# Second layer's attention: the normalisation statistics at other beats, and the product of the context on GpSimd in place of VectorE

## The chip, the core and the metric

The kernel is one launch on one core of a Trainium2 chip. The metric is device time in microseconds, lower is better. TensorE (PE) multiplies matrices, ScalarE (ACT) takes exponentials, VectorE (DVE) reduces and adds, GpSimd (POOL) does elementwise work in SBUF, and SyncE (SP) issues the DMAs. Each engine runs its own instructions in the order in which they were written and waits on semaphores for the others.

## The reference, cut to what matters

Two transformer layers with adaptive layer norm run over x of shape (8, 512, 128): attention and a mixture of experts, then attention with a distance bias and a spiking feed-forward. The change touches only the attention of the second layer, for each of 8 batches of 512 tokens, with 16 heads of 8 columns:

```
h = layernorm(x) * (1 + ca) + sa
qkv = h @ W_qkv + b_qkv
scores = q k^T / sqrt(8) + slope_h * min(s - t, 0)
y = softmax(scores) v                      # per head
x = x + ga * (y @ W_proj + b_proj)
```

## The kernel before

Each of the two attention layers is one phase, `attention_phase`, and `causal` is true for layer 0. In layer 1 (`causal` false) a batch `n` is 32 beats, `BPB`. Four heads make a group `G`, and a group takes 8 beats. Beat numbers below are those within a batch, `at`, from 0 to 31. All engines' programs are written out by loops over the same beats, but each engine goes through its own list at its own pace, held only by semaphores.

In a beat the following happens, with the lines of the profile:

- TensorE first makes the raw scores of which the row maximum is taken, 14 beats ahead of their use (`max_score`, L681, into the banks `at_Mb`). Two slots of `at_Mb` alternate, so the scores of beat b wait until VectorE has reduced those of beat b - 2.
- VectorE reduces them (`reduce_max`, L944, `mx`), one instruction per beat.
- TensorE then makes two tiles of keys by queries (`key_score`, L718, into three slots of `at_Sb`), ScalarE takes their exponentials (`exp`, L872, into `at_E`). A slot is free again when ScalarE has read it.
- On every second beat GpSimd multiplies the diagonal blocks of a finished key tile by a table (`diagonal`, L1048). TensorE multiplies the tiles by the values (`values`, L766), at the offsets in `CHUNKS`: the first tile's pieces 4 beats after GpSimd's turn in the program, the others' 3 beats or more.
- Once in a group, GpSimd turns the maxima into shifts (`group_shifts`, L490 to L493, at beats 2, 10, 18, 26), TensorE transposes them (`max_T`, L662, at beats 4, 12, 20, 28), and ScalarE copies the group's output (`read_O`, L900) and the shifts (`shift_rows`, L857) out of PSUM.

Work of other batches is spread among these beats. For batch n + 2: VectorE's statistics (`front_stats`, L358, four instructions) and aggregation (`front_aggregate`, L366 four times, L369 and L370), GpSimd's power and normalisation (`front_powers` L376 at beat 20, `front_normalise` L383 at beat 21), and TensorE's transposes at beat 24. For batch n - 1, whose attention is finished: SP gathers denominators and outputs from `Oev`, VectorE takes reciprocals at beat 10 (`finish_recip`, L304), SP writes them to DRAM and spreads them over partitions (`finish_spread`, L312, L315, into `denB`), VectorE multiplies (`finish_context`, L323, `ctxT`) at beat 20, and at beat 22 TensorE projects the result into the next slot of `at_Mb` (`out_proj`, L343) and VectorE adds it to x (L350). GpSimd scales the projection's weights at beat 25 (L331 to L335). On an engine the group's own work of a beat comes before these extra steps; on VectorE the reduction and the addition of L350 come first.

VectorE runs front statistics in batches 0 to 5 (for batches 2 to 7) and the context's product in batches 1 to 7 of this phase. In batches 6 and 7 VectorE has the statistics of the next phase instead, at beats 12 and 16, and 2 and 6.

Of the kernel before, what the change touches and what calls it, by code (L numbers as in the profile page):

```python
# [22 lines left out]
NBATCH, SEQ, D = 8, 512, 128  # L23
# [489 lines left out]
def attention_phase(nc, dram, sb, layer):  # L513

    causal = layer == 0
# [3 lines left out]
    with ExitStack() as ctx:  # L519
# [18 lines left out]
        s = sb["attention"] = sb["at"][layer]  # L538
        ex, spk = sb["ex"], sb["sp"]
# [4 lines left out]
        last_b = NBATCH - 1  # L544
# [390 lines left out]
        @block.vector  # L935
        def _(v):
            def reduce_max(G, t):
                n = m_slot[("max", G, t)]
                v.wait_ge(s["m_fill"], n + 1)
                if t == 0 and G >= 2:  # L940
                    v.wait_ge(s["nmx"], G - 1)
                src = Mb[:, 2 * (n % 2):2 * (n % 2) + 2, :]
                if not causal:
                    v.tensor_reduce(mx[:, G % 2, :, t % 2, t // 2], src, AX.X, ALU.max).then_inc(s["m_read"], 1)  # L944
                elif t < 4:
                    qt = 3 - t // 2
                    v.tensor_reduce(mx[:, G % 2, :, t % 2, qt], src[:, :, 0:(qt + 1) * P], AX.X, ALU.max)\  # L947
                     .then_inc(s["m_read"], 1)
                else:
                    qt = 5 - t  # L950
                    v.tensor_reduce(mx[:, G % 2, :, :, qt],  # L951
                                    src[:, :, 0:2 * (qt + 1) * P].rearrange("p c (a w) -> p c a w", a=2),
                                    AX.X, ALU.max).then_inc(s["m_read"], 1)

            def add_out(b):
                n = m_slot[("out", b)]
                v.wait_ge(s["m_fill"], n + 1)
                finish_add(v, sb, s, b, Mb[:, 2 * (n % 2), :])
                v.wait_ge(s["xup"], b + 1)
                v.sem_inc(s["m_read"], 1)  # L960

            for beat in range(START, END):
                if m_of(beat) is not None:
                    reduce_max(*m_of(beat))
                if out_of(beat) is not None:
                    add_out(out_of(beat))
                n, at = divmod(beat, BPB)
                if causal and beat == -4:
                    v.wait_ge(sb["x1"], 16)
                    front_stats(v, sb, s, 1)  # L970
                    front_aggregate(v, sb, s, 1)
                if at == LN_AT - 7 and 2 <= n + 2 <= last_b:
                    if causal and n == 0:
                        v.wait_ge(sb["x_rest"], 16)
                    front_stats(v, sb, s, n + 2)
                if at == LN_AT - 6 and 2 <= n + 2 <= last_b:
                    front_aggregate(v, sb, s, n + 2)
                if causal and (n, at) == (4, 3):
                    v.wait_ge(sb["experts_loaded"], 48)
                    v.tensor_scalar(sb["hi"]["w1"][:], sb["w_raw"]["w1"][:], 1.0, None, ALU.mult).then_inc(ex["hi1"], 1)  # L980
                if causal and (n, at) == (4, 15):
                    v.wait_ge(ex["hi1"], 1)
                    v.tensor_tensor(sb["lo"]["w1"][:], sb["w_raw"]["w1"][:], sb["hi"]["w1"][:].bitcast(F32), ALU.subtract)\
                     .then_inc(ex["lo1"], 1)
                if causal and (n, at) == (5, 3):
                    v.wait_ge(ex["hi3"], 1)
                    v.tensor_tensor(sb["lo"]["w3"][:], sb["w_raw"]["w3"][:], sb["hi"]["w3"][:].bitcast(F32), ALU.subtract)
                if causal and (n, at) == (6, 10):
                    expert_stats(v, sb, ex, 0)
                if causal and (n, at) == (6, 14):  # L990
                    v.wait_ge(s["s_fill"], s_slot[("ln", last_b)] + 1)
                    expert_normalise(v, sb, ex, 0)
                if causal and (n, at) == (6, 23):
                    v.wait_ge(s["s_read"], s_slot[("elog", 0)] + 1)
                    route_shift(v, sb, ex, 0, sb["route"]["raw"][:])
                if causal and (n, at) == (7, 3):
                    route_softmax(v, sb, ex, 0)
                if causal and (n, at) == (7, 5):
                    route_top(v, sb, ex, 0)
                if causal and (n, at) == (7, 7):  # L1000
                    route_weights(v, sb, ex, 0)
                if not causal and (n, at) == (6, 12):
                    v.wait_ge(s["norm"], NBATCH)
                    spike_stats(v, sb, spk, 0)
                if not causal and (n, at) == (6, 16):
                    v.wait_ge(s["s_fill"], s_slot[("ln", last_b)] + 1)
                    spike_normalise(v, sb, spk, 0)
                if not causal and (n, at) == (7, 2):
                    spike_stats(v, sb, spk, 1)
                if not causal and (n, at) == (7, 6):  # L1010
                    v.wait_ge(s["s_fill"], s_slot[("sln", 0)] + 1)
                    spike_normalise(v, sb, spk, 1)
                if at == RECIP_AT and 1 <= n <= last_b:
                    finish_recip(v, sb, s, n - 1)
                if not causal and (n, at) == (1, CTX_AT):
                    v.wait_ge(ex["xup"], NBATCH)
                if at == CTX_AT and 1 <= n <= last_b:
                    finish_context(v, sb, s, n - 1)

        @block.gpsimd  # L1020
        def _(p):
# [16 lines left out]
            def decayed(n):  # L1038

                scaled_values(p, sb, s, n, s_slot[("v", n)] + 1)  # L1040
# [22 lines left out]
            for beat in range(START, END + 2):  # L1063
                if beat >= 2 and (beat - 2) % 2 == 0:
                    G, t = divmod(beat - 2, BPG)
                    if G < ALLG:
                        diagonal(G, t // 2)
                n, at = divmod(beat, BPB)
                G, off = divmod(beat + LEAD - BPG, BPG)
                if off == 0 and 0 <= G < ALLG:  # L1070
                    shifts(G)
                if causal and beat == -3:
                    front_powers(p, sb, s, 1)
                    normalise(1)
                if not causal and beat == 0:
                    xb = sb["x"][:, last_b * SEQ:]
                    p.wait_ge(ex["t1"], NBATCH)
                    p.tensor_tensor(xb, xb, sb["ctxT"][:], ALU.add).then_inc(ex["xup"], 1)
                if EARLY.get(beat) in ("q", "k"):
                    split(EARLY[beat], 1)  # L1080
                if at == LN_AT - 4 and 2 <= n + 2 <= last_b:
                    front_powers(p, sb, s, n + 2)
                if at == LN_AT - 3 and 2 <= n + 2 <= last_b:
                    normalise(n + 2)
                if at == Q_AT + (2 if causal else 1) and FIRST <= n + 2 <= last_b:
                    split("q", n + 2)
                if not causal and at == K_AT + 1 and FIRST <= n + 2 <= last_b:
                    split("k", n + 2)
                if causal and at == 3 and FIRST <= n + 1 <= last_b:
                    split("k", n + 1)  # L1090
                if not causal and (n, at) in ((6, 13), (7, 3)):
                    spike_powers(p, sb, spk, n - 6)
                if causal and (n, at) == (6, 6):
                    p.memset(sb["hs"][:, :, 1, :], 0.0).then_inc(ex["zero"], 1)
                if causal and (n, at) == (6, 12):
                    expert_powers(p, sb, ex, 0)
                if causal and (n, at) == (6, 18):
                    p.wait_ge(s["s_read"], s_slot[("eln", 0)] + 1)
                    expert_split(p, sb, ex, 0, sb["h_hi0"][:], sb["h_lo0"][:])
                if not causal and at == V_AT + 1 and 1 <= n + 1 <= last_b:  # L1100
                    decayed(n + 1)
                if at == WEIGHTS_AT % BPB and 0 <= n - WEIGHTS_AT // BPB <= last_b:
                    if n == WEIGHTS_AT // BPB:
                        p.wait_ge(sb["gates_ready" if causal else "gates_late"], 16)
                    finish_weights(p, sb, s, layer, n - WEIGHTS_AT // BPB)
# [989 lines left out]
```

## Time and profile before

| | |
|---|---|
| median of 3 runs | 1036.01 us (1034.02 to 1037.21) |
| profiled execution: its time, its span | 1032.57 us, 1030.8 us |
| granted TensorE clock, mean of the span | 0.983 |
| busy share of the span | PE 90%, ACT 73%, DVE 76%, POOL 52% |
| second layer's attention | about 587 to 958 us of the span |

The time of an execution is that of the whole launch; the span runs from the first to the last profiled instruction. Busy shares are averages over phases of different kinds, and a matmul's end is modelled. A row of a timeline gives the start in us from the span's start, the us that it covers, the engine, the line, the operation, its output and inputs with their shapes, the number of instructions merged in it, and in brackets the idle time of the engine before it with what ended that.

### The profile page before, as it was taken

To read this page: it belongs to the slowest core of one execution; us is meant where nothing else is said; L and a number is where in the kernel's file an instruction comes from. 1 tells how busy PE (TensorE), PEld (TensorE's weight loads), DVE (VectorE), ACT (ScalarE), POOL (GpSimd) and SP (SyncE) were. 2 spreads that over 40 slices of the span, in tenths; PEclk is the share of its full clock that TensorE was granted. 3 is DMA by queue.
4 is the path that set the end of the run, shared out by engine and by line. 5 is a ranking of instruction groups with operands and counts; after the bars stand their busy time and mean duration, and the time that the engine had idled before them with its cause. 6 is when DMAs were issued, how large, how long until landed. Compare 5 with 4: busy or idle time off the path is not lost. (4 is left out here: it accounts for less than half of the span.)

```text
span 1030.8 us, 23002 instructions
## 1 busy us (share of the span) xinstructions
PE 926.3 (90%) x8664; PEld 512.4 (50%) x8664; DVE 782.6 (76%) x1326; ACT 749.8 (73%) x1380; POOL 535.5 (52%) x748
## 2 busy tenths in 40 slices
PE   5789899889888999999999799899999999889896
PEld 3234343334436888888888533333333333333575
DVE  4778878877855776767877678879798898894476
ACT  2488888778786566676655489788888898889663
POOL 4376766677541111332112078676777868566343
PEclk9699999999999999999999999999999999999998
DMA  7323432222105532335223021111202021100011
GB/s 178 104 73 115 136 94 78 60 76 61 40 26 141 160 92 58 109 94 154 77 78 109 7 84 33 56 37 51 75 14 76 12 87 33 56 14 14 24 32 52
DMA packets 63598, 73.91 MB, mean 72 GB/s; under 512 B 14136, under 2 KB 46008, under 8 KB 63104
## 3 DMA queue, kind: packets, MB, share of 16 engines
q1 hardware_dynamic: 62336, 69.23, 23.5%
q10 hardware_dynamic: 1152, 3.21, 1.0%
q8 instruction: 69, 1.13, 0.5%
q14 instruction: 41, 0.34, 0.1%
HBM read 39.24 MB, written 2.77 MB: 41 GB/s over the span
## 5 line engine op out<-in xcount | busy, mean ns | idle before, releaser
L872 ACT ACTIVATE at_E<-at_Sb 128x512 f32<-128x512 f32 x832 | 442.1, 598 | 78.2 <-PE at_Sb L718 72.4
L944 DVE TENSOR_REDUCE mx<-at_Mb 128x2 f32<-128x1024 f32 x242 | 281.6, 1216 | 41.3 <-PE at_Mb L681 40.1
L718 PE MATMUL at_Sb<-QP,KP 64*128 64x512 bf16 (+3 forms) x1024 | 195.9, 341 | 16.3 <-ACT full_k L419 7.1
L766 PE MATMUL at_Ob<-at_E,VP 128*32 128x256 f32 (+2 forms) x2816 | 204.7, 371 | 1.9 <-POOL at_E L1048 0.6
L1048 POOL TENSOR_TENSOR at_E<-at_E,factor 128x512 f32<-128x512 f32 x128 | 162.4, 1273 | 75.2 <-ACT at_E L872 65.2
L681 PE MATMUL at_Mb<-KP,QP 62*128 62x512 bf16 x996 | 169.4, 348 | 17.3 <-DVE mx L944 16.1
L947 DVE TENSOR_REDUCE mx<-at_Mb 128x2 f32<-128x768 f32 (+1 forms) x128 | 136.7, 1085 | 52.0 <-PE at_Mb L681 51.0
L1059 POOL TENSOR_SCALAR_AFFINE_SELECT at_E<-at_E 128x512 f32<-128x512 f32 x128 | 79.8, 644 | 72.4 <-ACT at_E L872 72.4
L718 PEld LDWEIGHTS at_Sb<-QP,KP 64*128 64x128 bf16 x1024 | 72.9, 95 | 75.6 <-ACT at_E L872 31.4
L681 PEld LDWEIGHTS at_Mb<-KP,QP 62*128 62x128 bf16 x996 | 51.1, 95 | 103.5 <-issue 49.1
L766 PEld LDWEIGHTS at_Ob<-at_E,VP 128*32 128x32 f32 x2816 | 58.3, 108 | 88.6 <-issue 66.6
L1498 DVE TENSOR_TENSOR ex_hh<-ex_R,ex_th 128x512 f32<-128x512 f32 x88 | 64.6, 734 | 49.4 <-ACT ex_th L1435 48.7
L1435 ACT ACTIVATE ex_th<-ex_z 128x512 f32<-128x512 f32 x88 | 55.6, 631 | 63.5 <-DVE ex_z L1488 62.1
L1488 DVE SCALAR_TENSOR_TENSOR ex_z<-ex_Ab,columns,ex_up 128x512 f32<-128x512 f32 (+1 forms) x104 | 77.6, 746 | 29.2 <-ACT ex_up L1420 26.1
L1603 PEld LDWEIGHTS ex_Yb<-ex_w,ex_hh 128*128 128x128 f32 x704 | 91.1, 191 | 14.3 <-DVE ex_hh L1498 7.9
L1603 PE MATMUL ex_Yb<-ex_w,ex_hh 128*128 128x128 f32 x704 | 93.7, 276 | 3.7 <-DVE ex_hh L1498 3.6
L1420 ACT ACTIVATE ex_up<-ex_Bb,columns 128x512 f32<-128x512 f32 x96 | 65.2, 679 | 22.8 <-PE ex_Bb L1587 21.1
L1178 POOL TENSOR_TENSOR ex_rstd<-ex_ve,mhalf 128x4 f32<-128x4 f32 x8 | 8.2, 1020 | 128.0 <-DVE ex_ve L1172 128.0
L766 PE MATMUL at_Ob<-at_E,VD 128*32 128x128 f32 (+1 forms) x1024 | 60.6, 332 | 0.0
L951 DVE TENSOR_REDUCE mx<-at_Mb 128x4 f32<-128x1024 f32 x64 | 58.9, 949 | 1.9 <-PE at_Mb L681 1.7
L1585 PE MATMUL ex_Ab<-ex_h_hi,ex_w_hi 128*128 128x512 f32 x104 | 50.3, 483 | 3.0 <-PEq L519 1.3
L900 ACT ACTIVATE Oev<-at_Ob 128x512 f32<-128x512 f32 x64 | 38.2, 597 | 7.3 <-PE at_Ob L766 7.3
(212 smaller groups left out, 1443.0 us busy)
## 6 DMA issues: line engine op xcount, KB each, us to landing
QP<-q SPq DMA_DIRECT2D x96, 128.0 KB, 2.4
KP<-k SPq DMA_DIRECT2D x91, 128.0 KB, 2.4
ex_R<-rw_dram SPq DMA_DIRECT2D x32, 256.0 KB, 3.4
ctxN<-Oev SPq DMA_DIRECT2D x16, 256.0 KB, 2.5
denB<-rdram SPq DMA_DIRECT2D x64, 64.0 KB
ex_R<-rw_dram SPq DMA_DIRECT2D x16, 224.0 KB, 3.7
ex_R<-rw_dram SPq DMA_DIRECT2D x16, 192.0 KB, 3.5
ex_R<-rw_dram SPq DMA_DIRECT2D x16, 160.0 KB, 3.2
```

Source lines behind the costliest of these rows:

```text
L681: return pe.matmul(out[:, c, at:at + width], QP[p0:p0 + ROWS_M, b % 2, hp, qt * P:(qt + 1) * P], KP[p0:p0 + ROWS_M, b % 2, hp, 0:width], s ...
L718: return pe.matmul(out[:, at:at + SEQ - q0], KP[p0:p0 + ROWS_H, b % 2, 2 * g + a, kt * P:(kt + 1) * P], QP[p0:p0 + ROWS_H, b % 2, 2 * g + ...
L766: last = pe.matmul(Ob[VW * i:VW * (i + 1), 0, q0:q1], weights_of(b, G, kt, i, q0), moving, start=(kt == 0 and q0 == 0), stop=False, skip_g ...
L872: nc.scalar.activation(dst, src, ACT.Exp).then_inc(s["s_read"], 1)
L944: v.tensor_reduce(mx[:, G % 2, :, t % 2, t // 2], src, AX.X, ALU.max).then_inc(s["m_read"], 1)
L947: v.tensor_reduce(mx[:, G % 2, :, t % 2, qt], src[:, :, 0:(qt + 1) * P], AX.X, ALU.max)\
L1048: p.tensor_tensor(blocks, blocks, factor[:, GROUP * g:GROUP * (g + 1), :], ALU.mult)\
L1059: last = p.affine_select(out=blocks, in_=blocks, compare_op=ALU.is_ge, fill=0.0, base=0, pattern=[[0, GROUP], [1, P]], channel_multiplier=-1)
L1420: nc.scalar.activation(up3[:, q, :], Bb[:, q, :], ACT.Identity, bias=b3[:, j:j + 1]).then_inc(s["u3"], 1)
L1488: v.scalar_tensor_tensor(z[0:rows, q, :], Ab[0:rows, q, :], b1[0:rows, j:j + 1], up3[0:rows, q, :], ALU.add, ALU.mult).then_inc(s["z"], 1)
L1498: v.tensor_tensor(hh[:, r % 2, :], R[:, r % RING, :], th[:, r % 2, :], ALU.mult)\
L1603: last = pe.matmul(Yb[:, 0, t * P:(t + 1) * P], hidden[:, t * P:(t + 1) * P], w2[:, j, :], start=(j == 0 and t == 0), stop=(j == N - 1), s ...
```

## The change

In layer 1 VectorE's statistics move from beat 17 to beat 13 and the aggregation from beat 18 to beat 16. The context's product moves from VectorE at beat 20 to GpSimd at beat 18, where it stands behind that beat's diagonal product and shifts. VectorE's one wait for `ex["xup"]` goes: GpSimd itself did that work, earlier in its own order. Layer 0 stays as it is, and so does the product of the last batch, which VectorE does in the next phase.

```diff
@@ vector @@
-                if at == LN_AT - 7 and 2 <= n + 2 <= last_b:
+                if at == (LN_AT - 7 if causal else 13) and 2 <= n + 2 <= last_b:
                     if causal and n == 0:
                         v.wait_ge(sb["x_rest"], 16)
                     front_stats(v, sb, s, n + 2)
-                if at == LN_AT - 6 and 2 <= n + 2 <= last_b:
+                if at == (LN_AT - 6 if causal else 16) and 2 <= n + 2 <= last_b:
                     front_aggregate(v, sb, s, n + 2)
@@
-                if not causal and (n, at) == (1, CTX_AT):
-                    v.wait_ge(ex["xup"], NBATCH)
-                if at == CTX_AT and 1 <= n <= last_b:
+                if causal and at == CTX_AT and 1 <= n <= last_b:
                     finish_context(v, sb, s, n - 1)
@@ gpsimd @@
+                if not causal and at == CTX_AT - 2 and 1 <= n <= last_b:
+                    finish_context(p, sb, s, n - 1)
```

In layer 1 `LN_AT` is 24 and `CTX_AT` is 20.

## Rows read from the trace of the kernel before

**Rows 1.** Waits of TensorE in the phase: engine, line, what for: us, times, longest.

```profile
PE at_Mb L681 <- DVE mx L944: 16.1, 29, 1.6
```

**Rows 2.** VectorE's timeline, beat 15 of batch 2, then beats 15 to 22 of batch 3.

```profile
706.30 3.49 DVE L944 TENSOR_REDUCE mx<-at_Mb 128x2 f32<-128x1024 f32 x3 [0.62 <-PE at_Mb L681]
...
752.36 3.49 DVE L944 TENSOR_REDUCE mx<-at_Mb 128x2 f32<-128x1024 f32 x3 [0.24 <-PE at_Mb L681]
755.77 0.86 DVE L358 BATCH_NORM_STATS2 st<-x 128x6 f32<-128x128 f32 x4
756.54 1.21 DVE L944 TENSOR_REDUCE mx<-at_Mb 128x2 f32<-128x1024 f32 x1
757.67 0.37 DVE L366 BATCH_NORM_AGGREGATE mv<-st 128x2 f32<-128x6 f32 x4
758.07 0.17 DVE L369 TENSOR_SCALAR nmean<-mv 128x4 f32<-128x4 f32 x1
...
758.22 2.35 DVE L944 TENSOR_REDUCE mx<-at_Mb 128x2 f32<-128x1024 f32 x2
760.49 0.68 DVE L323 TENSOR_TENSOR ctxT<-ctxN,denB 128x512 f32<-128x512 f32 x1
761.09 2.35 DVE L944 TENSOR_REDUCE mx<-at_Mb 128x2 f32<-128x1024 f32 x2
```

**Rows 3.** TensorE's and ScalarE's timeline, beats 13 to 23 of batch 3, in part.

```profile
749.97 2.02 ACT L872 ACTIVATE at_E<-at_Sb 128x512 f32<-128x512 f32 x4
...
751.93 0.39 PE L681 MATMUL at_Mb<-KP,QP 62*128 62x512 bf16 x2
...
756.37 0.39 PE L681 MATMUL at_Mb<-KP,QP 62*128 62x512 bf16 x2
...
757.81 0.39 PE L681 MATMUL at_Mb<-KP,QP 62*128 62x512 bf16 x2 [0.27 <-DVE mx L944]
...
758.45 1.08 ACT L872 ACTIVATE at_E<-at_Sb 128x512 f32<-128x512 f32 x2 [0.36 <-PE at_Sb L718]
...
760.14 2.22 ACT L872 ACTIVATE at_E<-at_Sb 128x512 f32<-128x512 f32 x4
...
762.36 1.16 PE L343 MATMUL at_Mb<-wog,ctxT 128*128 128x128 f32 x8
...
763.49 0.39 PE L681 MATMUL at_Mb<-KP,QP 62*128 62x512 bf16 x2
```

**Rows 4.** Timeline of batch 1, beats 18 to 21, three engines, in part.

```profile
661.30 1.27 POOL L1048 TENSOR_TENSOR at_E<-at_E,factor 128x512 f32<-128x512 f32 x1 [0.94 <-PE at_Sb L718]
...
663.53 1.27 POOL L1048 TENSOR_TENSOR at_E<-at_E,factor 128x512 f32<-128x512 f32 x1
663.55 1.27 DVE L369 TENSOR_SCALAR nmean<-mv 128x4 f32<-128x4 f32 x1
...
666.08 0.39 PE L681 MATMUL at_Mb<-KP,QP 62*128 62x512 bf16 x2 [1.58 <-DVE mx L944]
```

**Rows 5.** Stretches: length, busy us (x) of five engines, granted clock, DMA share, GB/s.

```profile
667.14:670.56 3.42, 3.35 (x30) 1.74 (x31) 2.91 (x4) 1.75 (x4) 2.55 (x3) 0.50 0.01 1
...
661.25:709.71 48.46, 44.77 (x476) 16.86 (x476) 41.11 (x47) 40.02 (x78) 34.80 (x43) 0.96 0.16 45
```

**Rows 6.** GpSimd's timeline, diagonal products of beats 18, 20 and 24 of batch 3.

```profile
755.95 1.27 POOL L1048 TENSOR_TENSOR at_E<-at_E,factor 128x512 f32<-128x512 f32 x1 [0.95 <-PE at_Sb L718]
...
758.17 1.27 POOL L1048 TENSOR_TENSOR at_E<-at_E,factor 128x512 f32<-128x512 f32 x1
...
765.29 1.27 POOL L1048 TENSOR_TENSOR at_E<-at_E,factor 128x512 f32<-128x512 f32 x1 [1.28 <-ACT at_E L872]
```

**Rows 7.** SP's issues of the spread in batches 5 and 7, and the product behind it.

```profile
846.52 2.81 SPq L315 DMA_DIRECT2D denB<-rdram  x4
...
935.91 2.81 SPq L315 DMA_DIRECT2D denB<-rdram  x4
...
940.56 0.69 DVE L323 TENSOR_TENSOR ctxT<-ctxN,denB 128x512 f32<-128x512 f32 x1 [1.46 <-DMA denB<-rdram]
```

## The prediction

> **What bounds the kernel now.** I read the waits of each engine first, then the timelines of VectorE, TensorE and ScalarE through one batch, then the stretches. TensorE is the pace of most of this phase, and the largest thing that it waits for is VectorE's reduction: 16.1 us in 29 places [rows 1]. That is a ceiling on what any relief of VectorE can return, since TensorE's other work and ScalarE's exponentials stay.
>
> Where in a batch does it wait? In batch 3, VectorE idles 0.24 us in front of beat 15 and then not at all up to beat 22 [rows 2]: eight reductions, the statistics, the aggregation and the product stand in one queue. TensorE's scores start 1.27 us after the start of the reduction two beats earlier: the reduction of beat 18 starts at 756.54 [rows 2], the scores of beat 20 at 757.81, with 0.27 us of waiting [rows 3]; that of beat 21 starts at 761.09 [rows 2], and the projection, which takes the next slot, at 762.36 [rows 3]. So beats 20 to 23 go at VectorE's pace.
>
> Batch 2 to batch 3 is 46.06 us (752.36 - 706.30 [rows 2]). The stretch from batch 1's statistics to batch 2's is 48.46 us [rows 5]. The excess of some 2.4 us begins at `nmean`: it takes 1.27 us instead of 0.17 [rows 2, 4]. It was issued at 663.55, just behind GpSimd's diagonal product at 663.53, and lasted as long as that product [rows 4]. TensorE then waited 1.58 us, and its granted clock fell to 0.50 (1.2 in place of 2.4 GHz) for 3.42 us, from 667.14 on [rows 4, 5]. In batch 3 `nmean` starts at 758.07, 0.10 us ahead of the product at 758.17 [rows 2, 6], and escapes.
>
> The Trainium skill, SBUF — State Buffer, section Who interferes with whom, says that VectorE's tensor_scalar can use a port pair shared with GpSimd, and that whoever issues first keeps it for the whole instruction. By that rule the one late `nmean` is an order of issue, and the trace agrees (1.27 us against 0.17).
>
> **The change, step by step.** The unit costs are spacings between starts. Statistics: 756.54 - 755.77 = 0.77 us. Aggregation with `nmean` and `ve`: 758.22 - 757.67 = 0.55. Product: 761.09 - 760.49 = 0.60 [rows 2]. A reduction: 1.21 long, started every 1.13 (2.35 - 1.21 = 1.14; 757.67 - 756.54 = 1.13). So the 0.24 us of idle before beat 15 is 0.32 of slack.
>
> *Batch 3 on VectorE.* The statistics behind beat 13 delay beat 14 by 0.77; the slack takes 0.32, so beats 15 and 16 are 0.45 late. The aggregation behind beat 16 makes beat 17 1.00 late: 754.63 (752.36 + 2 x 1.13) becomes 755.63. Beat 18 no longer has the statistics in front: 0.23 late, 756.77. From beat 19 the aggregation too is behind it: 0.32 early, and from beat 21 the product: 0.92 early.
>
> *Batch 3 on TensorE.* Beats 16 to 18 just fit. The scores of beat 19 go from 756.37 [rows 3] to 755.63 + 1.27 = 756.90, a new stall of 0.53. A beat of TensorE's own work there is about 1.11 us ((756.37 - 751.93) / 4 [rows 3]), so beat 20 comes at 758.04 by VectorE (756.77 + 1.27), 758.01 by itself: 0.23 later than the 757.81 of now. The gain must come behind it.
>
> *Batch 3 behind beat 20.* The next chain is ScalarE's. From the scores of a beat to its first exponential is 0.64 us (757.81 to 758.45). Then two exponentials, the copy of the output and of the shifts: 760.14 - 758.45 = 1.69. From that exponential, through the slot it frees, the scores and the values of beat 22, is 1.96, measured where VectorE isn't in the way (749.97 to 751.93). The projection is 763.49 - 762.36 = 1.13 [rows 3]. So the scores of beat 23 come 0.64 + 1.69 + 1.96 + 1.13 = 5.42 us after those of beat 20 at best: 758.04 + 5.42 = 763.46, against 763.49 now [rows 3]. Now it is 5.68 us, the 0.26 being VectorE's queue. The stall is moved forward, not removed: gain 0.03 us, and the same in batches 4 and 5.
>
> *Batch 2.* VectorE idles 0.62 in front of beat 15 [rows 2], 0.38 more slack. All of VectorE is then 0.38 earlier, beat 20 comes at 757.66 in batch 3's time, and the gain is about 0.4.
>
> *Batch 1.* Set against the diagonal product of beat 18 (661.30 and 755.95, 94.65 apart [rows 4, 6]), `nmean` is issued 0.13 us later than in batch 3 (663.55 + 94.65 = 758.20 against 758.07). With no idle in front to use, VectorE is about 0.37 later in my sum, so beat 23 comes 0.34 later than batch 3's now. But the 2.4 us of the collision go, if the new place is free. Gain about 2.1.
>
> *Is the new place free?* The aggregation starts 1.13 behind the reduction of beat 16 (753.95 + 1.13 = 755.08), `nmean` 0.40 later at 755.48 (758.07 - 757.67), and `ve` with the next reduction is issued within 0.15 of it (758.22 - 758.07 [rows 2]), by 755.63. GpSimd is idle from 755.00 to 755.95 there [rows 6]. The margin of issue is 0.48 us in front and 0.32 behind, where now it is 0.10. And both sides move together: where VectorE is late, TensorE's scores, the exponentials and GpSimd's next product are late too.
>
> *Batches 0, 6, 7.* Batch 0 has the moved statistics without a product or projection: beat 20 is later by 0.2, of which I leave 0.1 as a loss. Batch 6 keeps its own statistics and its projection comes from ScalarE's chain: nothing. In batch 7 there are no scores ahead any more: nothing.
>
> *The product on GpSimd.* No row has it there; the nearest is the diagonal product, of the same shape with two inputs in SBUF: 1.27 us [rows 6], which I take. At VectorE's 0.68 [rows 2] nothing below changes, at twice 1.27 the slack of batch 3 is gone. Behind it stand the diagonal product of beat 20, the power, the normalisation and the product of beat 22; TensorE asks for them three beats later, 3.3 us. GpSimd idles 1.28 us before its product of beat 24 [rows 6], so the 1.27 are made up by then. The product also waits for `denB`. That lands about 1.84 us behind the last issue (935.91 + 2.81 to 940.56 [rows 7]). In batch 5 that is 849.33 + 1.84 = 851.2, when GpSimd is free at about 850.3 (758.17, and two batches of 46.06): 0.9 us of waiting, which the three beats hold as well. The projection needs `ctxT` at beat 22 and gets it 2 to 3 us before (759.4 against 762.36 in batch 3). Cost: 0. If that cover were gone, each us that GpSimd is later than 2 us from now would be a us of the batch. The wait that is dropped is nothing.
>
> *Sum.* +0.1 (batch 0) - 2.1 (batch 1) - 0.4 (batch 2) - 0.1 (3 to 5) = -2.5 us. The profiled execution would go from 1032.57 (1.77 around its span) to 1030.1; on the median of the runs shown, which is 3.44 above it, 1036.0 - 2.5 = 1033.5. About 0.3%, 3.1 us, is what a measurement can tell from no change.
>
> **The rivals.**
>
> *More collisions in the timed runs.* Five batches (0, 2 to 5) escape by 0.10 us now. Slightly later reciprocals, which wait for a DMA, would make one or two more collide, and the timed median is 3.4 us above the profiled one. If that is why, the change takes these away as well: 1 or 2 times 2.1 on top, 1031.4 to 1029.3. Against it: the five margins are alike in the trace, and the extra 3.4 us need not lie here. Faster.
>
> *The stall is only moved.* If ScalarE's chain has no give, the new 0.53 us at beat 19 is not returned in batches 0 and 2 to 5: +2.6, which eats the 2.5. 1036.1, the same. For it: batch 3's sum closes by 0.03 us only. Against: VectorE's total work in these beats falls by 0.60.
>
> *The new place collides.* If `nmean` or `ve` lands on a diagonal product, as in batch 1 now, each of batches 0 and 2 to 5 pays at least 1.10 us (1.27 - 0.17) and batch 1 keeps its loss: 5 x 1.10 - 0.4 = +5.1, 1041.1, more where the clock falls. It decides from 0.32 us later, or 0.48 earlier, against GpSimd. Slower. Against it: the margins above, wider than now. By the Trainium skill's rule (SBUF — State Buffer, Who interferes with whom) the loser would stand for a whole product whenever the order of issue turns; batch 1 shows it once, at 1.27 us.
>
> **How the numbers follow.** My forecast 0.42, more collisions 0.33, only moved 0.13, new collisions 0.12. The forecast's own range is 1.2 us to each side (the median's distance to the highest run), so a quarter of it, 0.10, is past 0.3%: faster 0.33 + 0.10 = 0.43, the same 0.32 + 0.13 = 0.45, slower 0.12. The range goes from two more collisions, 1029.3, to the moved stall plus 1.2, 1037.3; it leaves out the slower rival and about 0.07 below.
>
> **What would show it.** Right: `nmean` at 0.17 in all six batches; one batch at 46 us also for batch 1, with no half clock in it; a new wait of about 0.5 us before beat 19's scores and shorter ones at 20 to 22; GpSimd's new product near 1.27 us, in batch 5 behind a wait for `denB`; no new wait of TensorE for GpSimd. Wrong: `nmean` at 1.27 anywhere, the batches 2 to 5 changed by more than 0.5 us, or TensorE waiting for `at_E` from GpSimd.

## The result, and the profile after

The changed kernel takes 1028.81 us (median of 15 runs, 1027.27 to 1031.37). The kernel before, timed 15 times beside it, takes 1033.18 (1029.14 to 1037.21), so the three runs shown ahead of the prediction (1036.01) lay 2.8 us above its usual median. The ratio is 0.9957 [0.994, 0.9973]: faster, by 4.4 us (2.8 to 6.2), where 2.5 were predicted. 1028.81 lies 0.5 us below the range.

The profiled execution took 1028.94 us with a span of 1027.2, against 1032.57 and 1030.8. Where the difference lies is read batch by batch: in us, from the first exponential of beat 23 in the batch before to that of beat 23 in this one (batch 0 from the phase's first exponential).

| batch | 0 | 1 | 2 | 3 | 4 | 5 | 6 | 7 | all |
|---|---|---|---|---|---|---|---|---|---|
| before | 33.99 | 49.27 | 46.06 | 46.07 | 46.10 | 46.07 | 48.35 | 41.27 | 357.18 |
| changed | 34.05 | 45.88 | 45.76 | 45.80 | 46.18 | 45.80 | 47.52 | 41.27 | 352.27 |
| difference | +0.06 | -3.39 | -0.30 | -0.27 | +0.08 | -0.27 | -0.83 | 0.00 | -4.91 |
| predicted | +0.1 | -2.1 | -0.4 | -0.03 | -0.03 | -0.03 | 0 | 0 | -2.5 |

The phase starts 1.04 us later in the changed profile, for reasons ahead of it; with that the span is 3.6 shorter.

TensorE's waits in the phase, as in [rows 1] (us, times, longest), then the one that GpSimd causes:

```profile
PE at_Mb L681 <- DVE mx L944: 6.5, 13, 1.0
...
PE at_Ob L766 <- POOL at_E L1046: 0.4, 1, 0.4
```

VectorE's timeline of batch 3, in answer to [rows 2]:

```profile
749.01 3.47 DVE L944 TENSOR_REDUCE mx<-at_Mb 128x2 f32<-128x1024 f32 x3
...
752.39 0.37 DVE L366 BATCH_NORM_AGGREGATE mv<-st 128x2 f32<-128x6 f32 x4
752.79 0.17 DVE L369 TENSOR_SCALAR nmean<-mv 128x4 f32<-128x4 f32 x1
752.87 0.16 DVE L370 TENSOR_SCALAR ve<-mv 128x4 f32<-128x4 f32 x1
752.94 6.87 DVE L944 TENSOR_REDUCE mx<-at_Mb 128x2 f32<-128x1024 f32 x6
```

TensorE and ScalarE in the same stretch, beats 19 to 23, in answer to [rows 3]:

```profile
754.22 0.39 PE L681 MATMUL at_Mb<-KP,QP 62*128 62x512 bf16 x2 [0.37 <-DVE mx L944]
...
755.35 0.39 PE L681 MATMUL at_Mb<-KP,QP 62*128 62x512 bf16 x2
...
759.55 1.16 PE L343 MATMUL at_Mb<-wog,ctxT 128*128 128x128 f32 x8
...
760.64 0.39 PE L681 MATMUL at_Mb<-KP,QP 62*128 62x512 bf16 x2
```

```profile
754.86 2.21 ACT L872 ACTIVATE at_E<-at_Sb 128x512 f32<-128x512 f32 x4 [0.46 <-PE at_Sb L718]
```

The aggregation, its two small operations, and then six reductions without a gap: the queue in front of beats 18 to 23 is gone. What is left is one stall of 0.37 us, before beat 19's scores at 754.22. Beat 20's follow at 755.35 without a wait, and beat 23's 5.29 us later (760.64), where it was 5.68.

GpSimd in batch 3, in answer to [rows 6], and its new product in batch 5, in answer to [rows 7]:

```profile
753.36 1.27 POOL L1046 TENSOR_TENSOR at_E<-at_E,factor 128x512 f32<-128x512 f32 x1 [0.95 <-PE at_Sb L718]
...
755.45 1.28 POOL L323 TENSOR_TENSOR ctxT<-ctxN,denB 128x512 f32<-128x512 f32 x1
756.68 1.27 POOL L1046 TENSOR_TENSOR at_E<-at_E,factor 128x512 f32<-128x512 f32 x1
...
848.41 1.27 POOL L323 TENSOR_TENSOR ctxT<-ctxN,denB 128x512 f32<-128x512 f32 x1 [0.93 <-DMA denB<-rdram]
```

`nmean` at 752.79 (above) stands 0.57 us ahead of GpSimd's product at 753.36. Over the phase, `nmean` with the least, median and greatest ns of one, and the stretch of batch 1 that answers to the 48.46 us of [rows 5], with its granted clock third from the end:

```profile
L369 DVE TENSOR_SCALAR nmean<-mv x6: 169/170/171, 616.4 to 844.8; 128x4 f32<-128x4 f32 x6
```

```profile
657.00:702.80 45.80, 44.03 (x482) 16.54 (x476) 39.41 (x45) 39.80 (x79) 35.33 (x45) 1.00 0.18 50
```

No collision is left, and batch 1 is as long as its neighbours, at full clock. Not all of its 3.39 us is the collision. From the first exponential of beat 20 to that of beat 23 it is 5.29 us instead of 8.07: that is 2.78 of them, and 0.39 of these is what the other batches gain there too (5.68 to 5.29). 0.61 lies ahead of beat 20, at the reciprocals, which waited 0.27 us for their DMA instead of 1.43. The 0.83 us of batch 6 are such a wait too (0 instead of 0.99). Together VectorE's seven reciprocals of the phase waited 1.2 us where they had waited 3.2 (the last numbers of the row: idle time in front, and its releaser's part):

```profile
L304 DVE RECIPROCAL rden<-den 128x64 f32<-128x64 f32 x7 | 3.8, 550 | 1.3 <-DMA den<-Oev 1.2
```

That is when a DMA happens to land: another execution of the changed kernel (below) has batch 6 at 49.13 us, with a wait of 1.71.

### The profile page after: what moved, and what is told of

Read it like the earlier page. It is cut to its first block and busy times, and to the rows that moved or that the text cites. A ratio compares the mean times of both kernels' runs of the same rounds, so it can differ in the third digit from the quotient of the medians.

```text
span 1027.2 us, 23002 instructions
## 1 busy us (share of the span) xinstructions
PE 931.0 (91%) x8664; PEld 513.0 (50%) x8664; DVE 776.5 (76%) x1319; ACT 747.8 (73%) x1380; POOL 541.3 (53%) x755
## 5 line engine op out<-in xcount | busy, mean ns | idle before, releaser
L718 PE MATMUL at_Sb<-QP,KP 64*128 64x512 bf16 (+3 forms) x1024 | 202.3, 342 | 16.7 <-ACT full_k L419 7.1
```

Of the source, the lines that this page charges most:

```text
L718: return pe.matmul(out[:, at:at + SEQ - q0], KP[p0:p0 + ROWS_H, b % 2, 2 * g + a, kt * P:(kt + 1) * P], QP[p0:p0 + ROWS_H, b % 2, 2 * g + ...
```

## The experiments

Batch lengths below are measured as in the table, and "steady" batches are 2 to 5.

### The statistics alone

```diff
-                if at == LN_AT - 7 and 2 <= n + 2 <= last_b:
+                if at == (LN_AT - 7 if causal else 13) and 2 <= n + 2 <= last_b:
...
-                if at == LN_AT - 6 and 2 <= n + 2 <= last_b:
+                if at == (LN_AT - 6 if causal else 16) and 2 <= n + 2 <= last_b:
```

> The statistics at beats 13 and 16 as in the change; the context's product stays on VectorE at beat 20. Theory A (the gain is that nmean no longer meets a diagonal product): nmean 0.17 us in all six batches, no half clock in batch 1, nearly the whole gain, 3 to 5 us, ratio 0.995 to 0.997; the product's 0.60 us stays hidden behind ScalarE's chain. Theory B (the gain is VectorE's queue made shorter by the product): under 1 us, ratio 0.999 to 1.002, since the new stall before beat 19 is there and nothing has left the queue.

Measured: 1029.12 us (12 runs), ratio 0.9967 [0.9944, 0.9989] against 1033.17 for the kernel before (32 runs). `nmean` takes 0.17 us in all six batches, batch 1 is 45.66 us, and TensorE's wait falls about as far as with the whole change (6.5 us above, 9.0 in a second trace):

```profile
PE at_Mb L681 <- DVE mx L944: 8.2, 14, 1.2
```

So the two moved lines of VectorE give, within the measurement, what the change gives (1028.81).

### The product alone

```diff
-                if at == CTX_AT and 1 <= n <= last_b:
+                if causal and at == CTX_AT and 1 <= n <= last_b:
...
+                if not causal and at == CTX_AT - 2 and 1 <= n <= last_b:
+                    finish_context(p, sb, s, n - 1)
```

> The product on GpSimd at beat 18 as in the change; statistics and aggregation stay at beats 17 and 18. Theory A: nmean still collides wherever VectorE is late (1.27 us, in batch 1 at least, perhaps in more, since GpSimd now holds its port 1.27 us longer per batch); the projection comes 0.2 us earlier in batches 2 to 5: gain 0 to 1.5 us, ratio 0.9985 to 1.001. Theory B: 3 to 5 us, ratio 0.995 to 0.997.

Measured: 1033.09 us (12 runs), ratio 0.9996 [0.9972, 1.0019]: no difference that can be told. TensorE waits as before, and `nmean` (us in all, mean ns) collides twice, in batches 1 and 2:

```profile
PE at_Mb L681 <- DVE mx L944: 16.2, 30, 1.6
...
L369 DVE TENSOR_SCALAR nmean<-mv 128x4 f32<-128x4 f32 x6 | 3.2, 537 | 0.2
```

It collides with something new. Batch 2, GpSimd and then VectorE:

```profile
710.47 1.27 POOL L323 TENSOR_TENSOR ctxT<-ctxN,denB 128x512 f32<-128x512 f32 x1
```

```profile
710.50 1.27 DVE L369 TENSOR_SCALAR nmean<-mv 128x4 f32<-128x4 f32 x1
```

With the statistics at their old beat, the product that leaves VectorE is itself the one that `nmean` runs into (663.51 and 663.54 in batch 1). It takes 0.6 us out of the queue and puts a second obstacle beside it: batches 3 and 4, without a collision, are 45.87 and 45.84 us, 0.2 shorter than before, and batches 1 and 2 are 46.96 and 48.10.

### The two small operations off VectorE

The kernel before, its statistics at their old beats and its product on VectorE, but `nmean` and `ve` computed by GpSimd at beat 20, in front of its power, where they are used:

```diff
-                    front_aggregate(v, sb, s, n + 2)
+                    front_aggregate(v, sb, s, n + 2, causal)
...
+                    if not causal:
+                        front_small(p, sb, s, n + 2)
                     front_powers(p, sb, s, n + 2)
```

> The kernel before, but nmean and ve are worked out by GpSimd at beat 20 in front of the power; all else at its old beat. Takes the collision away and nothing else (0.16 us less on VectorE, about 0.4 us more on GpSimd per batch). Theory A: 2.5 to 4.5 us faster, ratio 0.9955 to 0.9975, batch 1 at 46 us with no half clock, TensorE still waiting about 0.3 to 0.5 us before the scores of beats 20 to 22. Theory B: within 0.8 us of the kernel before.

Measured: 1028.01 us (12 runs), ratio 0.9944 [0.9925, 0.9964]. TensorE still waits almost as long as before, yet the time is at or below that of the whole change:

```profile
PE at_Mb L690 <- DVE mx L953: 13.3, 31, 1.0
...
L378 POOL TENSOR_SCALAR nmean<-mv 128x4 f32<-128x4 f32 x6 | 1.2, 196 | 0.0
L379 POOL TENSOR_SCALAR ve<-mv 128x4 f32<-128x4 f32 x6 | 1.2, 198 | 0.4
```

The longest wait is 1.0 instead of 1.6 us. Moving two instructions of 0.17 us to GpSimd is worth what the whole change is worth; the sum of TensorE's waits was a poor measure of it. But the run takes away more than the collision. VectorE's next reduction starts 0.29 us behind the aggregation, where it was 0.55, because VectorE no longer waits for the aggregation's results to work out the two:

```profile
661.41 0.37 DVE L366 BATCH_NORM_AGGREGATE mv<-st 128x2 f32<-128x6 f32 x4
661.70 2.33 DVE L953 TENSOR_REDUCE mx<-at_Mb 128x2 f32<-128x1024 f32 x2
```

From beat 20 to beat 23 it is 5.39 us instead of 5.68, and the steady batches, 45.77 to 46.44, are about as short as the change's. So this run has both effects, no collision and up to 0.3 us a batch from a queue shorter by 0.26, and does not tell them apart.

### The collision put back

The change, with the aggregation one beat later:

```diff
-                if at == (LN_AT - 6 if causal else 16) and 2 <= n + 2 <= last_b:
+                if at == (LN_AT - 6 if causal else 17) and 2 <= n + 2 <= last_b:
```

> The change with the aggregation at beat 17 instead of 16: by my sum of batch 3, nmean is then issued at about 756.6, inside GpSimd's diagonal product of beat 18 (755.95 to 757.22). Theory A (a collision costs what VectorE stands still, and TensorE behind it): nmean 0.6 to 0.8 us in most of the six batches, the scores of beat 20 about 0.6 us later, 2 to 4 us slower than the change: ratio to the kernel before 0.998 to 1.001. Theory B (the queue's length matters, not the place): nmean's wait is taken up, like the change, ratio 0.994 to 0.997.

Measured: 1032.34 us (12 runs), ratio 0.9992 [0.9976, 1.0008] against 1033.15 (20 runs). In batch 3, GpSimd and then VectorE:

```profile
753.38 1.28 POOL L1046 TENSOR_TENSOR at_E<-at_E,factor 128x512 f32<-128x512 f32 x1 [0.94 <-PE at_Sb L718]
```

```profile
753.67 0.37 DVE L366 BATCH_NORM_AGGREGATE mv<-st 128x2 f32<-128x6 f32 x4
754.07 0.61 DVE L369 TENSOR_SCALAR nmean<-mv 128x4 f32<-128x4 f32 x1
```

`nmean` is issued 0.69 us behind the product and lasts what is left of it, 0.61; it takes 0.57 to 0.66 us in all six batches. One beat undoes the gain. No half clock follows a collision here, and the steady batches are 46.40 to 47.11, some 0.7 us longer than the change's. Part of that is the reciprocals' DMA, which they waited for longer (0.33 to 1.02 us). At an equal wait the collision alone is left: 46.40 us with a wait of 0.33 here, 45.96 with 0.34 in the run with the statistics alone. The 0.44 between them is what `nmean` became longer by in batch 3 (0.61 against 0.17).

### The statistics far ahead of the crowded beats

The change with the statistics at beat 6 and the aggregation at beat 8; then the same with the product left on VectorE at beat 20; then the first with the reciprocals at beat 12 instead of 10:

```diff
-                if at == (LN_AT - 7 if causal else 13) and 2 <= n + 2 <= last_b:
+                if at == (LN_AT - 7 if causal else 6) and 2 <= n + 2 <= last_b:
...
-                if at == (LN_AT - 6 if causal else 16) and 2 <= n + 2 <= last_b:
+                if at == (LN_AT - 6 if causal else 8) and 2 <= n + 2 <= last_b:
```

> The change, but statistics at beat 6 and aggregation at beat 8, where VectorE idles 0.7 and 0.95 us per batch in front of beats 7 and 9. Theory A alone: like the change, ratio 0.9945 to 0.997. If the stall before beat 19 that the change brought is real cost (my account of the steady batches): no stall before beat 19, the exponentials of beat 20 0.4 to 0.5 us earlier in batches 0 to 5, so 2 to 3 us beyond the change: ratio 0.992 to 0.994. If nmean collides at its new place: 1.27 us there and slower than the change.

Measured: 1025.25 us (9 runs), ratio 0.9926 [0.9901, 0.995]. Steady batches are 45.35 to 46.04. TensorE's wait for VectorE is no shorter than with the change, and it waits a little for GpSimd:

```profile
PE at_Mb L681 <- DVE mx L944: 7.7, 15, 1.0
...
PE at_Ob L766 <- POOL at_E L1046: 1.7, 3, 0.8
```

> Statistics at beat 6, aggregation at 8, the product on VectorE at beat 20 as before. If moving the product gives nothing (as the run with the product alone moved suggests): like the far statistics with the product on GpSimd, ratio 0.991 to 0.994, and no wait of GpSimd for denB. If the product's 0.60 us counts once the statistics are out of the queue: 0.2 to 0.5 us per batch worse, ratio 0.994 to 0.996.

Measured: 1025.1 us (6 runs), ratio 0.9927 [0.9905, 0.9949], steady batches of 45.35 again: the same with the product on either engine. These are the lowest medians of the study, some 3.6 us below the change's, though the intervals of the ratios still overlap with its own. The phase is 351.23 us in the first of the two, 1.0 to 1.9 below the change's in two traces; where the rest of the 3.6 lies is open.

> Statistics at beat 6, aggregation at 8, product on GpSimd, and the reciprocal at beat 12 instead of 10. VectorE waits 0.5 to 1.3 us for the denominators' DMA at beat 10 in most batches; at beat 12 they have landed, and SP, which takes the reciprocals only behind the rows of beat 12, isn't delayed. If that wait costs: no wait before the reciprocal, 0.3 to 0.6 us per batch, 1 to 3 us beyond the far statistics alone, ratio 0.990 to 0.992. If TensorE and ScalarE hide it: the same as those, 0.992 to 0.994.

```diff
-            (14, 17, 20, 6, 9, 17, 19) if causal else (24, 26, 28, 8, 10, 20, 22))
+            (14, 17, 20, 6, 9, 17, 19) if causal else (24, 26, 28, 8, 12, 20, 22))
```

Measured: 1026.71 us (6 runs), ratio 0.9929 [0.9908, 0.9951]. No reciprocal waits for its DMA any more, TensorE's waits for VectorE fall further, and the steady batches stay at 45.34:

```profile
PE at_Mb L681 <- DVE mx L944: 3.4, 5, 1.0
```

The wait in front of the reciprocals is hidden only up to a point. With the statistics far ahead, batches whose reciprocals waited up to 0.81 us take 45.34 to 45.43 us, one with 1.03 takes 45.63 and one with 1.32 takes 45.96. The two others that are longer, batch 5 of this run (45.86) and of the first of the three (46.04, with a wait of 0.89), have mainly another cause: the product on GpSimd had waited 0.74 and 0.79 us for `denB` in batch 4, and TensorE then waited 0.62 and 0.66 us for GpSimd's `at_E`. With the product on VectorE there is no such wait.

### The change again, and the kernel before again

Kernels as they were, to see how much one profile says.

> The changed kernel once more, beside the others on the same chip. Both theories: ratio to the kernel before 0.994 to 0.997, nmean 0.17 us in six batches; about 1 us behind the kernel with nmean and ve on GpSimd, 2 to 4 us behind the far statistics.

Measured: 1029.53 us (9 runs), ratio 0.9961 [0.9941, 0.998]. `nmean` takes 0.17 us six times again; the phase is 353.10 us long against 352.27. The two traces together show what sets the length of a steady batch now. It follows the wait of its reciprocals for their DMA: 45.54 us without a wait, 45.76 to 45.80 with 0.14 to 0.19, 46.18 with 0.56, 46.30 with 0.66, 46.52 with 0.89. In the kernel before, waits of 0 to 0.62 all go with 46.06 to 46.10. That fits the statistics' new place: they now fill the idle time behind the reciprocals in which such a wait was made up.

> The kernel before, unchanged, for another profile. Is the spread of its runs (1029 to 1037 us) made of collisions? If so: the number of batches in which nmean takes 1.27 us differs from look to look (0 to 4), and each is worth 1.5 to 2.8 us between the beat 23 of its batch and the one before. If not: batch 1 alone collides in every look and the spread comes from the other phases.

> As the look before it: the number of collisions, and the time of the phase, which should rise by 1.5 to 2.8 us with each.

> As the look before it: the number of collisions, and the time of the phase, which should rise by 1.5 to 2.8 us with each.

> As the look before it: the number of collisions, and the time of the phase, which should rise by 1.5 to 2.8 us with each.

Measured: 1030.44, 1030.95, 1031.71 and 1031.41 us, one execution each. The first two have no collision; the third has `nmean` collide twice; the fourth has `ve` collide once (us in all, mean ns; first, third, fourth):

```profile
L369 DVE TENSOR_SCALAR nmean<-mv 128x4 f32<-128x4 f32 x6 | 1.0, 170 | 0.2
```

```profile
L369 DVE TENSOR_SCALAR nmean<-mv 128x4 f32<-128x4 f32 x6 | 3.2, 537 | 0.2
```

```profile
L370 DVE TENSOR_SCALAR ve<-mv 128x4 f32<-128x4 f32 x6 | 2.1, 344 | 0.0
```

The phase takes 354.69 and 354.55 us without a collision, 357.45 and 357.18 (the profile of before) with one that is followed by half clock, 356.76 with two of which one is. From beat 20 to beat 23, a collision with half clock costs 2.4 to 2.5 us (8.07, 8.13 and 8.15 against 5.68), one without 1.12 (6.80); the rest of what such batches are longer by is their reciprocals' wait. So collisions come and go between executions of one program.

How often do they come in the timed executions? These leave no trace, but each has its mean granted clock. Over the 52 executions of the kernel before that were timed with the experiments it is 0.9800, over 24 of the changed kernel 0.9823. The difference, 0.0023 of 1030 us, is 4.8 us more at half clock, or 1.4 stretches of 3.41 us (0.8 to 2.0 by the spread of the runs). The kernel with the product alone moved has 0.9793, those with the statistics alone or the small operations moved 0.9822 and 0.9823. In the five traces of the kernel before, three such stretches follow a collision (0.6 each); in the two of the changed kernel, none does. Others come without one: at 590 to 593 us in all five and in one of the two, and in batch 6 once in each kernel. So a single execution's mean clock doesn't count collisions (0.984 and 0.980 in the two traces without one), and the 1.4 is a difference of averages.

## Why the prediction was right in its main mechanism and wrong in its size

**The base.** The step that failed most is the one from the gain to a time: the forecast of 1033.5 stood on the median of three runs, 1036.0, and 15, 32 and 20 runs put the kernel before at 1033.2. That is 2.8 of the 4.7 us by which the forecast was too high. From the right base the same sum gives 1030.7, and the lower end of the range 1026.5. The other 1.9 us are the sum itself, -2.5 where 4.4 were measured, and there it is mainly the term for the collision that was too small: it took one in each execution. The distance of the three to the profiled execution (3.44 us) was a sign that I read only as a possible argument for a rival.

**Batch 1.** The mechanism was right: `nmean` is free in all batches, the half clock is gone, and batch 1 is a batch like the others. That a collision costs the batch what `nmean` loses is shown at both ends: 1.12 us for 1.09 in the kernel before, at full clock, and about 0.44 for 0.44 where it was put back. The experiment that moves only the small operations doesn't tell the collision from the shorter queue. The term was sized at 2.1 and measured 2.8 between beats 20 and 23. Of these, 2.4 are the collision, as priced, and 0.4 are the gain of every batch there; the sum had taken 0.3 off instead. 0.6 more come from a DMA.

**One collision per execution.** The sum took the profile's one. The traces show none to two, and the clock of the timed executions stands for 1.4 with half clock more than in the changed kernel. With 2.4 us each that is 3.4 us. Without any, the phase is 1.9 shorter than before's (354.6 against 352.7, two executions each), but only 0.8 of this lies in batches 1 to 5, where the change acts. 0.4 lies in batch 0, which is 33.07 us in the one changed trace that has no half clock in it, and 0.7 in batch 6, mostly at the DMA. Together 4.2, within the measured 2.8 to 6.2. So the rival of more collisions in the timed runs was partly true, and the measurement lies between it and the forecast. That the lower clock of the timed runs is due to collisions is inferred: it is low in both kernels where `nmean` can stand for a whole product (0.9800 and 0.9793) and higher in those where it can't (0.9815 to 0.9829, 0.9824 of them with the short collisions put back), but no timed execution shows where it fell.

**Batch 2, and batches 3 to 5.** Batch 2 gained 0.30 where 0.4 was predicted. In batch 3 the new stall before beat 19 is there, as predicted, but is 0.37 us instead of 0.53, and from beat 20 to beat 23 it is 5.29 instead of 5.42. The two differences add up to 0.29, and the batch gains 0.27 where 0.03 was predicted. ScalarE's chain had a little more give than a sum of four links measured in other places said. Batches 4 and 5 are +0.08 and -0.27, where their reciprocals waited 0.56 and 0.18 us: that the moved statistics would make a batch pay for this wait was not in the sum. The rival by which the stall is only moved does not hold.

**The product on GpSimd.** 1.27 us, in batch 5 behind 0.93 us of waiting for `denB`, as predicted. But TensorE waits 0.4 us for GpSimd behind it, which the sum put at nothing and named as a sign of being wrong. The wait falls between beat 23 of batch 5 and that of batch 6, which takes 47.52 us, where the third execution of the kernel before, its reciprocals waiting as little, has 47.26. So it cost about 0.3 us once; with the far statistics ahead of it such waits are 0.6 to 0.8 us long. It also brings nothing that shows in the time, alone (0.9996) or added to the far statistics (1025.25 against 1025.1). What the prediction did not see is that with the statistics in their old place it would be a new obstacle for `nmean`.

**The new place.** It is free in the two traces of the changed kernel, and the margin is a little wider than was worked out: in batch 3 the next reduction is issued at 752.94, 0.42 us ahead of GpSimd's product at 753.36, where 0.32 was predicted. The rival was real one beat further on: 0.57 to 0.66 us in every batch, and the gain gone.

**Batch 6** was put at 0. Its 0.83 us come from the DMA, which gave some 1.1 us, and from the product on GpSimd, which took 0.3 back.

## What to carry to other kernels

A short VectorE instruction beside GpSimd's products costs what the order of issue makes of it: look in several traces for a small operation whose duration jumps, and count its margin to the product, since one profile shows only that execution's luck. Moving such operations to where GpSimd is idle, or to the engine that uses them, was worth more here than taking a 0.6 us instruction out of the full queue. And base an absolute forecast on many runs, or state it as a difference.

## What the runs showed of the hardware

**The loser is not always the first of two.** In the fourth execution of the kernel before, `nmean` and GpSimd's product started together, `nmean` won, and `ve` 0.08 us behind it stood for the rest of the product. GpSimd, then VectorE:

```profile
661.15 1.30 POOL L1048 TENSOR_TENSOR at_E<-at_E,factor 128x512 f32<-128x512 f32 x1
```

```profile
661.15 0.17 DVE L369 TENSOR_SCALAR nmean<-mv 128x4 f32<-128x4 f32 x1
661.23 1.25 DVE L370 TENSOR_SCALAR ve<-mv 128x4 f32<-128x4 f32 x1
```

**The clock does not fall behind every such wait.** In the third execution, TensorE waited 1.57 us behind the collision of batch 4 at full clock, while behind that of batch 1 it fell to half for 3.41 us; the prediction priced a collision by the one case. With the product alone moved, a wait of 1.58 us in batch 1 passed at full clock too, and one of 1.57 in batch 2 did not.

```profile
805.77 0.39 PE L681 MATMUL at_Mb<-KP,QP 62*128 62x512 bf16 x2 [1.57 <-DVE mx L944]
```

**GpSimd is slowed as well.** Its normalisation took 2.18 us in batch 3 of the kernel before, and takes 1.74 with the product gone from VectorE (before, then after):

```profile
760.60 2.18 POOL L383 TENSOR_SCALAR xn<-x,nmean,rstd 128x128 f32<-128x128 f32 x4 [0.18 <-POOL rstd L376]
```

```profile
759.11 1.74 POOL L383 TENSOR_SCALAR xn<-x,nmean,rstd 128x128 f32<-128x128 f32 x4 [0.18 <-POOL rstd L376]
```

The Trainium skill, SBUF — State Buffer, section Who interferes with whom, says that a VectorE instruction with two inputs in SBUF contends with a GpSimd instruction that reads SBUF. The 0.44 us agree with it: VectorE's product, 0.68 us long [rows 2], had started at 760.49, just ahead of the normalisation. Where the product stays on VectorE but is over 0.3 us before the normalisation starts (the statistics alone, batch 3), it takes 1.75.
